# Cross-attention scores for the exponentials in 64-row halves, and an order written piece by piece

## The chip, the cores and the metric

The kernel runs on one core of one Trainium2 chip. The metric is the device time of one execution in microseconds (us). Times of both kernels are medians of several executions. One execution of the kernel before was also profiled, and all the rows below come from it.

## What is computed

Two transformer blocks follow one another on x (4 batches of 512 rows, 256 channels, fp32), with a context of 64 rows of 192 channels for each batch. All softmaxes have 16 heads of 16 channels.

```
block 0:  x = x + attn(LN1(x), LN2(ctx)) @ Wproj + bproj          # cross-attention
          x = x + gelu(LN3(x) @ W1 + b1) @ W2 + b2                # hidden width 1024
block 1:  x = x + attn(LN1(x), LN1(x)) @ o1.T + o1_b              # self-attention, 512 keys
          x = x + attn(LN2(x), ctx) @ o2.T + o2_b                 # cross-attention, 64 keys
          h, g = split(LN3(x) @ ff1.T + ff1_b);  x = x + (h * gelu(g)) @ ff2.T + ff2_b
attn(q, kv) = softmax(q k^T / sqrt(16)) v, head by head
```

The weights of block 1 are first rounded to 8-bit integers with one scale for each tensor, which the kernel works out itself from each weight's largest and smallest element.

## The kernel before

Nothing loops over batches in a fixed order. `graph()` lists the whole program as about 2000 tasks, each with its engine, an assumed duration, what it depends on, and which of the 8 PSUM banks it takes and gives back. `order()` goes through them once, as the program is built, and its answer is the order of instructions on each engine. At run time each engine follows its list and waits on semaphores, so an engine whose next instruction can't start holds all that stands behind it. In the kernel before, `order()` always takes the task with the smallest start, corrected by the length of what follows it (`LEAN`) and by a number from the table `SHIFT`, which has one number for each kind of task and batch. Where it expects TensorE (PE) to be free for more than 0.59 us (`WARM_FROM`), it puts a group of dummy products `ident @ ident` there, line 1112 (`warm`), whose result nobody reads. An fp32 product stands twice in the trace, so 160 dummies are 320 records.

Names: `xa` is the cross-attention of block 0, `sa` and `xb` are the two attentions of block 1; `b` is the batch. In `sa`, a `max` task makes scores for two heads in two banks (L1199) and VectorE (DVE) reduces them to row maxima (L1607). After these are transposed, written out and read back as two more rows of the query's operand, an `exp` task makes the scores again, transposed and with the maximum already taken off (L1241), and ScalarE (ACT) takes their exponentials out of the two banks in one instruction (L1478). A `val` task multiplies by the values (L1279).

In a cross-attention, `max` works with 64 of the 128 rows of PE's array for each matmul (L1214, two matmuls side by side on rows 0 to 63 and 64 to 127). Its maxima are split into two parts (`neg`, DVE, L1640 and L1643, two instructions each), and transposed (L1230). Then come the scores for the exponentials, which this change is about: for each of the two halves `m` of the heads, one PE task with 12 matmuls of 512 columns (L1256), 4 of them side by side, each on 32 rows of the array, and 4 that add the maximum (L1260, `sel` picks its rows). It takes four banks at once. Two exponentials of ACT follow for each half (L1478), and the product with the values (`val`, L1294).

Between the two blocks the weights of the feed-forward of block 1 are loaded in six pieces (`raw`, tensor `raw1b`, SyncE's queue), and DVE takes the maximum and minimum of each (`stats`, L1699 and L1700).

Of the kernel before, what the change touches and what calls it, by code (L numbers as in the profile page):

```python
# [86 lines left out]

PE_LAT, ACT_LAT, DVE_LAT, POOL_LAT = 0.2, 0.2, 0.15, 0.2
# [18 lines left out]
def graph():  # L107
# [85 lines left out]
    def outputs(inst, b, last, take=()):  # L193
        w = {"xa": "proj", "sa": "o1", "xb": "o2"}[inst]
        for t in range(T):
            st = f"out1:{inst}:{t}"
            add(PE, st, b, 4 * TR, PE_LAT, last + ([(PE, f"out1:{inst}:0", b)] if t else []), claim=[(st, b)], take=take if t == 0 else [],
# [15 lines left out]
    def self_attention(b, low):  # L213
# [20 lines left out]
        for qd in range(4):  # L234
            for hp in (2 * qd, 2 * qd + 1):
                for t in range(T):
                    st = f"max:sa:{hp}:{t}"
                    m, h2 = hp // 4, hp % 4 // 2
                    add(PE, st, b, 0.33, PE_LAT, [(SP_, f"qr:sa:{m}:{h2}", b), (SP_, f"kr:sa:{m}:{h2}", b)],
# [11 lines left out]
        for i, (qd, kt) in enumerate(units):  # L251
            for jp in range(2):
                st = f"exp:sa:{qd}:{kt}:{jp}"
                add(PE, st, b, 0.33, PE_LAT, [(SP_, f"negr:sa:{qd}", b)] + ([previous] if previous else []) +
# [7 lines left out]
            add(PE, st, b, 0.95, PE_LAT,  # L262
# [7 lines left out]
    def cross_attention(inst, b, low):  # L270
# [8 lines left out]
        for m in range(F):  # L279
            for t2 in range(2):  # L280
                st = f"max:{inst}:{m}:{t2}"
                add(PE, st, b, 0.8, PE_LAT, [(DVE_, f"ql:{inst}:{m}", b), (POOL_, f"ck:{inst}", b)],
                    claim=[(st, b, 0), (st, b, 1)])
                add(DVE_, st, b, WIDE_MAX, DVE_LAT, [(PE, st, b)], free=[(st, b, 0), (st, b, 1)])
        st = f"neg:{inst}"
        add(DVE_, st, b, 0.6, DVE_LAT, [(DVE_, f"max:{inst}:{m}:{t2}", b) for m in range(F) for t2 in range(2)], take=["neghl"])
# [3 lines left out]
        for m in range(F):  # L290
            both = [f"exp:{inst}:{u}:0:0" for u in (2 * m, 2 * m + 1)]
            step = add(PE, both[0], b, 1.1, PE_LAT, [(ACT_, f"neg:{inst}", b)] + ([(PE, f"exp:{inst}:0:0:0", b)] if m else []),
                       claim=[(st, b, i) for st in both for i in range(2)], take=[] if m else ["arena"],
                       give=[("neg", inst, b, 0)] if m == F - 1 else [])
            for st in both:
                previous = add(ACT_, st, b, WIDE_EXP, ACT_LAT, [step] + ([previous] if previous else
                               [lo_of["proj"]] if inst == "xa" else []), free=[(st, b, 0), (st, b, 1)], take=["probs"] * 2)
            st = f"val:{inst}:{m}:0"
            add(PE, st, b, 0.95, PE_LAT, [previous] + ([(PE, f"val:{inst}:{m - 1}:0", b)] if m else
                                                       [(ACT_, f"cv:{inst}", b)]),  # L300
# [1508 lines left out]
```

## Time and profile before

| | |
|---|---|
| median of 3 executions | 660.96 us (659.8 to 664.13) |
| the profiled execution, device time | 659.68 us |
| its span, first to last instruction | 656.8 us |
| busy, share of the span: PE, DVE, ACT, POOL | 94%, 75%, 60%, 26% |
| dummy products on PE | 160 in 38 groups, 47.9 us busy |

The device time of the profiled execution is 2.9 us above its span, and 1.3 us below the median. An engine is busy while an instruction of it is under way; for PE this holds the dummies, and the time that a matmul waits inside the array. Of two matmuls in a row the second starts before the first has ended, so the distance from start to start says what one costs.

### The profile page before, as it was taken

To read this page: it belongs to the slowest core of one execution; us is meant where nothing else is said; L and a number is where in the kernel's file an instruction comes from. 1 tells how busy PE (TensorE), PEld (TensorE's weight loads), DVE (VectorE), ACT (ScalarE), POOL (GpSimd) and SP (SyncE) were. 2 spreads that over 40 slices of the span, in tenths; PEclk is the share of its full clock that TensorE was granted. 3 is DMA by queue.
4 is the path that set the end of the run, shared out by engine and by line. 5 is a ranking of instruction groups with operands and counts; after the bars stand their busy time and mean duration, and the time that the engine had idled before them with its cause. 6 is when DMAs were issued, how large, how long until landed. Compare 5 with 4: busy or idle time off the path is not lost.

```text
span 656.8 us, 12058 instructions
## 1 busy us (share of the span) xinstructions
PE 618.5 (94%) x4444; PEld 432.0 (66%) x4444; DVE 494.2 (75%) x894; ACT 393.8 (60%) x543; POOL 168.9 (26%) x196
## 2 busy tenths in 40 slices
PE   6899999899999998889889899999999989999997
PEld 6778789789876662345333345788877434787886
DVE  5999966956677978897987855667779893685754
ACT  2774754676637446758565689764643688538452
POOL 4813257643202000015890012122300020112200
PEclk7999999999999998989998999999999999999999
DMA  7331000000472238402830000000185100000000
GB/s 248 118 103 49 8 1 9 7 2 11 148 195 48 99 111 240 131 8 97 205 88 3 4 4 1 1 1 1 37 239 146 34 4 3 1 1 1 1 33 32
DMA packets 21376, 40.68 MB, mean 62 GB/s; under 512 B 2656, under 2 KB 8448, under 8 KB 21056
## 3 DMA queue, kind: packets, MB, share of 16 engines
q1 hardware_dynamic: 21320, 39.91, 20.9%
q8 instruction: 37, 0.61, 0.4%
q14 instruction: 19, 0.16, 0.1%
HBM read 24.93 MB, written 14.97 MB: 61 GB/s over the span
## 4 chain that ended last, share of the span: by engine, by line
PE 75%; DVE 16%; issue 4%; ACT 2%; DMA 2%; SPq 1%; POOL 0%; DVEq 0%; ACTq 0%
PE banks L1094 28%; PE banks L1355 12%; DVE negmax L1607 8%; PE banks L1279 6%; PE banks L1112 5%; PE banks L1199 4%; PE banks L1241 4%; PE banks L1164 3%; PE banks L1305 3%; PE banks L1214 3%; PE banks L1294 2%; DMA raw1b<-in_w_dram 1%; PE banks L1256 1%; PE banks L1314 1%; DVE negmax L1612 1%
## 5 line engine op out<-in xcount | busy, mean ns | idle before, releaser
L1478 ACT ACTIVATE probs<-banks 128x1024 f32<-128x1024 f32 x160 | 155.2, 1025 | 50.3 <-PE banks L1241 42.2
L1607 DVE TENSOR_REDUCE negmax<-banks 128x2 f32<-128x1024 f32 x128 | 151.1, 1219 | 24.1 <-PE banks L1199 23.9
L1059 POOL TENSOR_TENSOR x<-x,rows 128x256 f32<-128x256 f32 x80 | 62.7, 817 | 66.7 <-DVE rowz L1574 66.7
L1038 POOL TENSOR_SCALAR vareps<-meanvar 128x4 f32<-128x4 f32 x20 | 5.2, 258 | 274.1 <-DVE meanvar L1566 273.6
L1279 PE MATMUL banks<-probs,vx 128*32 128x512 f32 x512 | 73.3, 648 | 0.1
L1688 DVE TENSOR_TENSOR hid_lo<-hid,hid_hi 128x512 fp32r<-128x512 f32 x64 | 45.9, 717 | 34.8 <-ACT hid_hi L1508 34.4
L1199 PE MATMUL banks<-k_stack,q_stack 48*128 48x512 f32 x256 | 58.5, 477 | 9.0 <-DVE negmax L1607 5.1
L1241 PEld LDWEIGHTS banks<-q_stack,k_stack 50*128 50x128 f32 x256 | 24.2, 191 | 59.5 <-issue 57.8
L1241 PE MATMUL banks<-q_stack,k_stack 50*128 50x512 f32 x256 | 56.0, 478 | 6.3 <-ACT probs L1478 3.3
L1508 ACT CAST hid_hi<-hid 128x512 fp32r<-128x512 f32 x64 | 39.7, 620 | 30.1 <-DVE hid L1681 29.2
L1094 PE MATMUL banks<-hiT,wn_b 128*128 128x512 f32 x128 | 51.3, 401 | 0.1
L1199 PEld LDWEIGHTS banks<-k_stack,q_stack 48*128 48x128 f32 x256 | 24.7, 189 | 40.3 <-issue 36.2
L1094 PE MATMUL banks<-loT,wn_b 128*128 128x512 f32 x128 | 50.5, 395 | 0.0
L1112 PE MATMUL banks<-ident 128*128 128x128 f32 x320 | 47.9, 299 | 1.5 <-POOL ident L1026 1.5
L1500 ACT ACTIVATE hid<-banks,vec 128x512 f32<-128x512 f32 x32 | 22.0, 689 | 43.3 <-PE banks L1094 43.2
L1112 PEld LDWEIGHTS banks<-ident 128*128 128x128 f32 x320 | 43.2, 210 | 6.8 <-issue 4.4
L1612 DVE TENSOR_REDUCE negmax<-banks 128x16 f32<-128x1024 f32 x32 | 37.6, 1216 | 10.7 <-PE banks L1214 10.5
L1409 ACT ACTIVATE full_t<-banks,vec 128x512 f32<-128x512 f32 x40 | 30.5, 775 | 17.7 <-PE banks L1164 17.6
L1355 PE MATMUL banks<-w_mlp_hi,hid_hi 128*128 128x256 f32 x128 | 37.4, 293 | 0.9 <-ACT probs L1478 0.9
L1580 DVE TENSOR_TENSOR loT<-full_t,hiT 128x512 fp32r<-128x512 f32 x40 | 30.6, 789 | 9.7 <-ACT hiT L1415 9.6
L1574 DVE TENSOR_SCALAR rowz<-x,meanvar,rstd 128x256 f32<-128x256 f32 x80 | 30.4, 444 | 8.1 <-POOL rstd L1041 6.4
L1503 ACT ACTIVATE hid<-banks,vec,qs 128x512 f32<-128x512 f32 x32 | 24.9, 777 | 19.0 <-PE banks L1094 19.0
(186 smaller groups left out, 1402.8 us busy)
## 6 DMA issues: line engine op xcount, KB each, us to landing
q_stack<-q_sa SPq DMA_DIRECT2D x32, 192.0 KB, 4.4
k_stack<-k_sa SPq DMA_DIRECT2D x32, 192.0 KB, 4.4
k_sa<-k_parts SPq DMA_DIRECT2D x8, 512.0 KB, 3.2
q_sa<-qx_rows SPq DMA_DIRECT2D x8, 512.0 KB, 3.1
raw1b<-in_w_dram SPq DMA_DIRECT2D x6, 512.0 KB, 4.6
x<-in_x_dram SPq DMA_DIRECT2D x4, 512.0 KB, 7.2
raw<-in_w_dram SPq DMA_DIRECT2D x2, 1024.0 KB, 9.8
raw1a<-in_w_dram SPq DMA_DIRECT2D x8, 256.0 KB, 2.8
```

The costliest lines, as they stand in the source:

```text
L1059: nc.gpsimd.tensor_tensor(xs[b][:, t, :], xs[b][:, t, :], rows[:, r, :], ALU.add).then_inc(S(f"biased{b}"), 1)
L1094: last = nc.tensor.matmul(out_, lhs, rhs, start=(i == 0), stop=(i == len(pairs) - 1))
L1112: nc.tensor.matmul(o[:, 0:128], ident[:], ident[:], start=True, stop=True)
L1199: mm = nc.tensor.matmul(o[:, par, :], q_stack[b % 2][r:r + 3 * HD, hp, t * 128:t * 128 + 128], k_stack[b % 2][r:r + 3 * HD, hp, :], start= ...
L1241: mm = nc.tensor.matmul(o[:, par, :], k_stack[b % 2][r:r + 3 * HD + 2, hp, kt * 128:kt * 128 + 128], q_stack[b % 2][r:r + 3 * HD + 2, hp, ...
L1279: mm = nc.tensor.matmul(bank(pv)[VW * j:VW * j + VW, :], vx[b % 2][:, kt, h * VS:h * VS + VW], probs[:, (first + j) % NP, :], start=(kt == ...
L1355: mm = nc.tensor.matmul(o, a_, w_, start=(m == 0 and i == 0 and t % 2 == 0), stop=(m == M - 1 and i == len(ps_) - 1), skip_group_check=True)
L1478: nc.scalar.activation(probs[:, first % NP:first % NP + 2, :], o, ACT.Exp, scale=SCALE).then_inc(release((st, b)), 1)
L1508: nc.scalar.copy(hid_hi[:, m % 2, :], hid[work(LNS[int(name[-1])][-1], b)][:, m % 2, :]).then_inc(S("hid_hi"), 1)
L1607: nc.vector.tensor_reduce(negmax[b][:, t, c:c + 3:2], o, AX.X, ALU.max, negate=True).then_inc(release((st, b)), 1)
L1612: nc.vector.tensor_reduce(negmax[b][:, 2 * t2:2 * t2 + 2, :].rearrange("p i (r c) -> p r i c", r=2)[:, :, :, 4 * m:4 * m + 4], o.rearrange ...
L1688: nc.vector.tensor_tensor(hid_lo[w][:, m % 2, :], hid[w][:, m % 2, :], hid_hi[:, m % 2, :], ALU.subtract).then_inc(S("hid_lo"), 1)
```

## The change

1. The scores for the exponentials of a cross-attention become four tasks instead of two. Each has 6 matmuls and 2 that add the maximum, two of them side by side on 64 rows each, and takes two banks. The number of matmuls (16 for each half of the heads, 32 for each cross-attention) stays. ACT's exponentials stay as they are. To make this fit, the columns of the weights for queries and keys are put into another order on the host, `sel` and `picks` are made twice as wide, and `neg` needs one copy and one subtraction on DVE instead of two and two.
2. `order()` no longer weighs starts. Each task has a number of its own in the table `PLACE`, and of the tasks that are ready the one with the smallest number is next, engine by engine. The assumed durations change as well: 0.235 us for a pair of 64-row matmuls instead of 0.33, and 0.19 us (`RETILE`) where PE changes the way the array is cut.

```diff
-        for m in range(F):
-            both = [f"exp:{inst}:{u}:0:0" for u in (2 * m, 2 * m + 1)]
-            step = add(PE, both[0], b, 1.1, PE_LAT, [(ACT_, f"neg:{inst}", b)] + ([(PE, f"exp:{inst}:0:0:0", b)] if m else []),
-                       claim=[(st, b, i) for st in both for i in range(2)], take=[] if m else ["arena"],
-                       give=[("neg", inst, b, 0)] if m == F - 1 else [])
+        for u in range(4):
+            st = f"exp:{inst}:{u}:0:0"
+            add(PE, st, b, 0.93, PE_LAT, [(ACT_, f"neg:{inst}", b)] + ([previous] if previous else []),
+                claim=[(st, b, 0), (st, b, 1)], take=["arena"] if not previous else [],
+                give=[("neg", inst, b, 0)] if u == 3 else [])
...
+RETILE, PAIR, VAL = 0.19, 0.235, 0.88
...
-        for k, at in ready.items():
-            eng = k[0]
+        for k in sorted(ready, key=place.get):
+            eng, at = k[0], ready[k]
...
-            start = max(at + lead, engine[eng])
+            start = max(at + lead, engine[eng] + (RETILE if eng == PE and tiles != tiling(k[1]) else 0.0))
...
-            rank = (start - LEAN * (tail[k] / 100.0) + PUSH.get(k, 0.0), -tail[k])
-            if best is None or rank < best[0]:
-                best = (rank, start, k, got)
+            best = (start, k, got)
+            break
...
-        "exp:xb": (-232.397, 1.367, 0, -2.492), "ext": (-0.825, 0, 0, 0), "gate": (-1.186, 0.118, -25.651, -5.614),
+        ("ck:xa", 0): (29,),
+        ("ck:xa", 1): (85,),
...
                         for n, (ql, kl) in enumerate(((0, 0), (1, 0), (0, 1))):
-                            for g in range(4):
-                                p_, a_ = slice(32 * g, 32 * g + 32), g % 2 * 128
-                                nc.tensor.matmul(o[g // 2][:, g % 2, :], kcb[b % 2][p_, m, kl, a_:a_ + 128], qx[p_, ql, :],
-                                                 start=(n == 0), stop=False, tile_position=(32 * g, 0))
-                        for g in range(4):
-                            p_ = slice(32 * g, 32 * g + 32)
-                            mm = nc.tensor.matmul(o[g // 2][:, g % 2, :], sel[p_, m, :], negT[slot][p_, :], start=False,
-                                                  stop=True, tile_position=(32 * g, 0))
+                            for r in range(2):
+                                nc.tensor.matmul(o[:, r, :], kcb[b % 2][p_[r], m, kl, i * 128:i * 128 + 128],
+                                                 qx[p_[r], ql, :], start=(n == 0), stop=False,
+                                                 tile_position=(64 * r, 0))
+                        for r in range(2):
+                            mm = nc.tensor.matmul(o[:, r, :], sel[p_[r], qd, :], negT[slot][p_[r], :], start=False,
+                                                  stop=True, tile_position=(64 * r, 0))
...
-                    for g in range(2):
-                        nc.vector.tensor_copy(cols[:, 0, g], nm[:, g]).then_inc(S("neghl_hi"), 1)
-                    dve.wait_ge(S("neghl_hi"), 2 * i + 2)
-                    for g in range(2):
-                        ins = nc.vector.tensor_tensor(cols[:, 1, g], nm[:, g], cols[:, 0, g], ALU.subtract)
-                    ins.then_inc(S("neghl"), 1)
+                    nc.vector.tensor_copy(cols[:, :, 0:8], nm).then_inc(S("neghl_hi"), 1)
+                    dve.wait_ge(S("neghl_hi"), i + 1)
+                    nc.vector.tensor_tensor(cols[:, :, 8:16], nm, cols[:, :, 0:8], ALU.subtract).then_inc(S("neghl"), 1)
```

The new table keeps the large sequence: block 0 for the four batches, the self-attentions of batches 0, 1 and 2 one after the other over their end, the cross-attentions and feed-forwards of batches 0 and 1, then the self-attention of batch 3, and the rest. Within it nearly every piece stands elsewhere. Counted over the whole list of PE, there are 25 groups of dummies with 115 products instead of 38 with 160 (28 of the 115 stand before the first projection of the queries, of the 160 it was 26), and 290 neighbours that cut the array differently instead of 333.

Three places follow. On PE, the scores of batch 1 of `xa` stand as follows before (L1112 is a dummy group, L1214 the `max` scores of batch 2, L1294 its product with the values).

```order
L1230 MATMUL banks<-ident,neghl 128x128 x4
L1122 MATMUL banks<-ident,ctx_z 96x128 x2
L1112 MATMUL banks<-ident 128x128 x3
L1256 MATMUL banks<-qx_rows_64,kcb_74 128x512 x12
L1260 MATMUL banks<-negT_82,sel 128x512 x4
L1256 MATMUL banks<-qx_hi_65,kcb_74 128x512 x12
L1260 MATMUL banks<-negT_82,sel 128x512 x4
L1214 MATMUL banks<-kcb_73,qx_rows_56 128x256 x24
```

Now the same place reads (L1654 is the output projection of batch 0, L1815 and L1819 are the scores, L1774 the `max` scores of batch 2).

```order
L1654 MATMUL banks<-w_att_lo,hiT_147 128x256
L1815 MATMUL banks<-qx_rows_64,kcb_74 128x512 x6
L1819 MATMUL banks<-negT_82,sel 128x512 x2
L1815 MATMUL banks<-qx_rows_64,kcb_74 128x512 x6
L1819 MATMUL banks<-negT_82,sel 128x512 x2
L1815 MATMUL banks<-qx_hi_65,kcb_74 128x512 x6
L1819 MATMUL banks<-negT_82,sel 128x512 x2
L1815 MATMUL banks<-qx_hi_65,kcb_74 128x512 x6
L1819 MATMUL banks<-negT_82,sel 128x512 x2
L1774 MATMUL banks<-kcb_73,qx_hi_57 128x256 x24
```

The dummies ahead of the scores are gone, the output projection stands there instead, and the scores pass into the next `max` without another cut of the array between them.

On DVE, the second place is where the first pieces of `raw1b` are reduced between the maxima of `sa` (L1607 for batch 1, `negmax_114`). Before:

```order
L1626 TENSOR_TENSOR neg_cols<-negmax_113,neg_cols 128x8x2
L1699 TENSOR_REDUCE ext<-raw1b 128x1
L1700 TENSOR_REDUCE ext<-raw1b 128x1
L1607 TENSOR_REDUCE negmax_114<-banks 128x2 x2
L1699 TENSOR_REDUCE ext<-raw1b 128x1
L1700 TENSOR_REDUCE ext<-raw1b 128x1
L1607 TENSOR_REDUCE negmax_114<-banks 128x2 x2
```

Now (L2252 and L2253 are the reductions of `raw1b`, L2163 the maxima, L2156 the low part of the queries):

```order
L2163 TENSOR_REDUCE negmax_114<-banks 128x2
L2252 TENSOR_REDUCE ext<-raw1b 128x1
L2253 TENSOR_REDUCE ext<-raw1b 128x1
L2163 TENSOR_REDUCE negmax_114<-banks 128x2 x2
L2156 SCALAR_TENSOR_TENSOR qx_rows_64<-banks,prods,qx_rows_64 128x512
L2163 TENSOR_REDUCE negmax_114<-banks 128x2 x2
L2252 TENSOR_REDUCE ext<-raw1b 128x1
L2253 TENSOR_REDUCE ext<-raw1b 128x1
L2163 TENSOR_REDUCE negmax_114<-banks 128x2 x2
L2252 TENSOR_REDUCE ext<-raw1b 128x1
L2253 TENSOR_REDUCE ext<-raw1b 128x1
L2252 TENSOR_REDUCE ext<-raw1b 128x1
```

Four maxima and one other instruction stand between the first and the second piece instead of two maxima; the third and fourth piece now stand back to back. On SyncE's queue the load of the second piece has moved up from behind four loads of `q_stack` and `k_stack` to behind the write of one piece of `k`.

The third place is DVE's list near the start, where the first low part of a query (`qx_rows_145`) is made; `rowz` is the normalised x of a batch. Before:

```order
L1535 BN_STATS ctx_six<-ctx_rows_93 128x6
L1537 BN_AGGR ctx_mv<-ctx_six 128x2
L1574 TENSOR_SCALAR rowz_53<-x_51,meanvar_100,rstd_108 128x256 x4
L1598 TENSOR_TENSOR qx_rows_145<-banks,qx_rows_145 128x512
L1530 TENSOR_TENSOR w_att_lo<-raw_127,w_att_hi 128x512
```

Now:

```order
L2130 TENSOR_SCALAR rowz_53<-x_51,meanvar_100,rstd_108 128x256 x4
L2107 TENSOR_TENSOR kc<-banks,kc 128x128
L2119 BN_STATS six_97<-x_52 128x6 x4
L2122 BN_AGGR meanvar_101<-six_97 128x2 x4
L2154 TENSOR_TENSOR qx_rows_145<-banks,qx_rows_145 128x512
L2136 TENSOR_TENSOR loT_67<-full_t_68,hiT_66 128x512
```

The normalisation of batch 2 stood right ahead of the query's low part; now it stands five rows up, ahead of the keys.

## Rows read from the trace of the kernel before

**Rows 1.** The page: span, and busy time of each engine.

```profile
span 656.8 us, 12058 instructions
PE 618.5 (94%) x4444; PEld 432.0 (66%) x4444; DVE 494.2 (75%) x894; ACT 393.8 (60%) x543; POOL 168.9 (26%) x196
```

**Rows 2.** Busy time of each engine by stretch; PEclk is the granted clock.

```profile
21.00:240.00 219.00, 211.30 (x1631) 171.22 (x1630) 172.11 (x331) 127.17 (x196) 77.95 (x88) 1.00 0.19 55
240.00:400.00 160.00, 146.10 (x887) 62.84 (x887) 129.03 (x199) 108.39 (x131) 45.91 (x44) 0.94 0.32 86
```

**Rows 3.** The dummies' line alone, by stretch, PE first.

```profile
0.00:21.00 21.00, 10.63 (x52) 10.36 (x52) 0.84 0.81 279
21.00:240.00 219.00, 10.11 (x72) 8.67 (x70) 1.00 0.19 55
...
sum 656.80, PE 47.90 PEld 43.24; mean PE 6.84 PEld 6.18
```

**Rows 4.** Timeline of PE: the scores of batch 1 of xa.

```profile
60.21 0.96 PE L1256 MATMUL banks<-qx_rows,kcb 32*128 32x512 f32 x12
61.01 0.40 PE L1260 MATMUL banks<-negT,sel 32*128 32x512 f32 x4
61.24 0.85 PE L1256 MATMUL banks<-qx_hi,kcb 32*128 32x512 f32 x12
61.93 0.39 PE L1260 MATMUL banks<-negT,sel 32*128 32x512 f32 x4
```

**Rows 5.** Timeline of PE: whole-array matmuls and a change of cut.

```profile
41.58 0.40 PE L1094 MATMUL banks<-hiT,w_att_hi 128*128 128x512 f32 x1
41.81 0.39 PE L1094 MATMUL banks<-loT,w_att_hi 128*128 128x512 f32 x1
42.05 0.40 PE L1094 MATMUL banks<-hiT,w_att_lo 128*128 128x512 f32 x1
42.37 1.95 PE L1294 MATMUL banks<-probs,vc 64*32 64x512 f32 x32
44.25 0.50 PE L1094 MATMUL banks<-hiT,w_att_hi 128*128 128x512 f32 x1
44.59 0.39 PE L1094 MATMUL banks<-loT,w_att_hi 128*128 128x512 f32 x1
```

**Rows 6.** Timeline of PE: two separate pairs of 64-row matmuls.

```profile
206.28 0.74 PE L1241 MATMUL banks<-q_stack,k_stack 50*128 50x512 f32 x4
206.95 0.38 PE L1355 MATMUL banks<-w_mlp_hi,hid_hi 128*128 128x256 f32 x1
```

**Rows 7.** Timeline of PE: the last cross-attention, where PE waits for ACT.

```profile
590.85 0.42 PE L1260 MATMUL banks<-negT,sel 32*128 32x512 f32 x4
592.47 1.09 PE L1294 MATMUL banks<-probs,vc 64*32 64x512 f32 x16 [1.20 <-ACT probs L1478]
```

**Rows 8.** Timeline of all engines there: ACT's four exponentials.

```profile
590.39 3.77 ACT L1478 ACTIVATE probs<-banks 128x1024 f32<-128x1024 f32 x4 [1.46 <-PE banks L1260]
```

**Rows 9.** Timeline of DVE and PE, from 254 us: a wait for raw1b.

```profile
254.98 1.22 DVE L1699 TENSOR_REDUCE ext<-raw1b 128x1 f32<-128x1024 f32 x1 [2.03 <-DMA raw1b<-in_w_dram]
256.12 1.21 DVE L1700 TENSOR_REDUCE ext<-raw1b 128x1 f32<-128x1024 f32 x1
257.24 1.22 DVE L1607 TENSOR_REDUCE negmax<-banks 128x2 f32<-128x1024 f32 x1
...
258.60 0.49 PE L1199 MATMUL banks<-k_stack,q_stack 48*128 48x512 f32 x2 [2.27 <-DVE negmax L1607]
259.03 1.94 PE L1279 MATMUL banks<-probs,vx 128*32 128x512 f32 x8
...
262.47 1.06 PE L1279 MATMUL banks<-probs,vx 128*32 128x512 f32 x8
```

**Rows 10.** Stretches in the self-attentions, with the granted clock.

```profile
259.00:262.40 3.40, 3.40 (x16) 1.03 (x14) 3.27 (x3) 0.67 (x1) 0.00 (x0) 0.50 0.74 249
344.30:351.20 6.90, 6.90 (x30) 2.23 (x30) 3.05 (x3) 2.75 (x4) 0.81 (x2) 0.51 0.02 5
```

**Rows 11.** Timeline of DVE and PE near the start.

```profile
23.93 2.82 DVE L1574 TENSOR_SCALAR rowz<-x,meanvar,rstd 128x256 f32<-128x256 f32 x4 [0.70 <-POOL rstd L1041]
26.68 0.68 DVE L1598 TENSOR_TENSOR qx_rows<-banks,qx_rows 128x512 fp32r<-128x512 f32 x1
...
27.41 1.68 PE L1214 MATMUL banks<-kcb,qx_rows 64*128 64x256 f32 x24 [2.09 <-DVE qx_rows L1598]
```

**Rows 12.** Groups by line: DVE's two steps of neg.

```profile
L1643 DVE TENSOR_TENSOR neghl<-negmax,neghl 128x32 fp32r<-128x32 f32 x16 | 3.1, 237 | 0.3
L1640 DVE CAST neghl<-negmax 128x32 fp32r<-128x32 f32 x16 | 2.1, 178 | 0.2
```

More of the change, by code:

```diff
@@ L85, in after, with tiling @@
         self.tasks[key][2] += deps
+def tiling(st):
+    name, *rest = st.split(":")
+    if name in ("max", "exp"):
+        return "rows64" if rest[0] == "sa" else "rows64" if name == "max" else "rows64"
+    if name == "val":
+        return "cols32" if rest[0] == "sa" else "rows64 cols32"
+    return "whole"
+RETILE, PAIR, VAL = 0.19, 0.235, 0.88
 PE_LAT, ACT_LAT, DVE_LAT, POOL_LAT = 0.2, 0.2, 0.15, 0.2
@@ L285, in cross_attention @@
         st = f"neg:{inst}"
-        add(DVE_, st, b, 0.6, DVE_LAT, [(DVE_, f"max:{inst}:{m}:{t2}", b) for m in range(F) for t2 in range(2)], take=["neghl"])
+        add(DVE_, st, b, 0.35, DVE_LAT, [(DVE_, f"max:{inst}:{m}:{t2}", b) for m in range(F) for t2 in range(2)], take=["neghl"])
         add(PE, st, b, 4 * TR, PE_LAT, [(DVE_, st, b)], claim=[(st, b)], give=["neghl"])
@@ L352, with order @@
 ONLY = {("work", "sa"): (0, 1), ("work", "xb"): (0, 1)}
-LEAN = 0.213
-def order(tasks):
+def order(tasks, place):
     after, missing = {k: [] for k in tasks}, {}
@@ L381, in order @@
     slots = {}
-    out, table = [], None
+    out, table, tiles = [], None, None
     def places(x_):
@@ L446, in order @@
         del ready[k]
+        if eng == PE:
+            tiles = tiling(st)
         if eng == ACT_:
@@ L581, with places @@
-ORDER, WHERE, END = order(TASKS)
+def places(tasks):
+    seen, place = {}, {}
+    for eng, st, b in tasks:
+        kind = ":".join(x_ for x_ in st.split(":") if not x_.isdigit())
+        n = seen.get((eng, kind, b), 0)
+        seen[eng, kind, b] = n + 1
+        place[eng, st, b] = PLACE[eng][kind, b][n]
+    return place
+ORDER, WHERE, END = order(TASKS, places(TASKS))
 def mine(eng):
@@ L638, in prob_tiles @@
         _, inst, qd, kt, jp = st.split(":")
-        if inst != "sa":
-            tiles[(f"exp:{inst}:{int(qd) + 1}:0:0", b)] = at + 2
         tiles[(st, b)] = at
-        for i in range(2 if inst == "sa" else 4):
+        for i in range(2):
             user[at + i] = (f"val:{inst}:{qd}:{kt}" if inst == "sa" else f"val:{inst}:{int(qd) // 2}:0", b)
-        at += 2 if inst == "sa" else 4
-        if inst != "sa" and qd == "2":
+        at += 2
+        if inst != "sa" and qd == "3":
             for m in range(F):
```

607 lines of the change are left out of this document (519 added, 88 removed), and 172 rows, old and new, of tables (PLACE, SHIFT).

## Prediction, before the changed kernel was run

> **What bounds the kernel now.** I read the page first. PE is busy for 618.5 of 656.8 us, DVE for 494.2, ACT for 393.8 [rows 1], so work added to PE costs its length unless it falls into a hole of PE. Are there holes? The busy time holds 47.9 us of dummies, and the dummies stand where the order expected PE to wait [rows 3]. With the 38.3 us in which PE is plainly idle, about 86 us are not needed for the result. The view by stretch says where: from 21 to 240 us PE is busy for 211.3 of 219 us, 10.1 us of it dummies; from 240 to 400 us, in the self-attentions of batches 0 to 2, it is idle for 13.9 of 160 us while DVE works for 129.0, and the granted clock averages 0.94 [rows 2, 3]. The change therefore has two sides: it makes PE's necessary work longer, and it has a chance at the 86 us.
>
> **The scores.** A half of the heads now takes 1.03 us, from the start at 60.21 to that of the next half at 61.24, and the next half follows without a gap [rows 4]. It is four rounds of four matmuls side by side, 0.258 us a round. After the change the same 16 matmuls are eight rounds of two. What does a round of two cost? No row shows eight of them on one chain. From below, a whole-array matmul of 512 columns costs 0.23 us from start to start (41.58, 41.81) [rows 5]. From above, two pairs of 64-row matmuls that are claimed and signalled apart took 0.67 us up to the next matmul, 0.335 each [rows 6]. I take 0.258, the round of the same 512 columns with the boundary between pieces in it: a piece of four rounds costs 1.03 us, four pieces 4.12 us, where two halves cost 2.06. That is 2.06 us more for each of the 8 cross-attentions, 1.6 by the lower bound, 3.3 by the upper.
>
> The Trainium skill, TensorE: Matmul & The Clock Gate, section Part 3: Packing small matmuls, gives 3.07 times the speed for four 32-row tiles at 512 columns. The rows give 4 x 0.23 / 0.258 = 3.6 times; the measurement decides. By the page a half would have cost 1.20 us before, and the eight cross-attentions would lose about 3 us less.
>
> Where does it lie on the path? In the last cross-attention PE waits 1.20 us for the exponentials, and ACT needs 3.77 us for four of them [rows 7, 8]; four pieces of 1.03 us run almost beside that, and I cost them at nothing (if that cover fails, 2 us more). In the other seven, PE has work of other batches queued behind the scores, so there I charge the full length: **+14.4 us** (11 to 23). Holes that the pieces fill are counted with the dummies below. Taking two banks instead of four is worth nothing by itself: in the rows of batch 1 the second half starts as the first ends [rows 4].
>
> **Cuts of the array.** 333 neighbours on PE's list cut the array differently before, 290 do now; part of this is that 64-row scores stand next to 64-row `max` scores. From the last whole-array matmul at 42.05 to the column-cut `val` at 42.37 are 0.32 us where 0.23 is usual, and the first whole-array matmul after it takes 0.34 [rows 5]. So a switch costs 0.09 to 0.11 us, and 43 of them give **-4.3 us**. The Trainium skill, TensorEngine Tiling (Array Packing), Key Properties, says that changing the mode drains the engine. A full drain would cost what overlaps otherwise, 0.40 less 0.23 us, and by that the term would be -7.3; the rows show only a part of it.
>
> **Dummies.** Up to 21 us 26 of them stood in the list (52 records, two for each), now 28 do. The wait there is for loads, so I count nothing. Outside, 134 took 47.9 less 10.6 = 37.3 us, 0.278 each [rows 3]; now 87 stand there, so **-13.1 us**, if the holes are gone and not only unfilled. They are mostly in block 0, where the longer scores and the output projection of another batch now stand in their place. If all the holes stay, this term is 0. I take the full value, since the holes that were filled with dummies and those now filled with scores are the same ones.
>
> **The first pieces of raw1b.** At 254.98 DVE has waited 2.03 us for the second piece; behind it in its queue is a maximum of batch 1, and PE waits 2.27 us for the bank that this maximum frees [rows 9]. Directly after that the granted clock stands at half, 1.2 GHz, for 3.4 us: the `val` of 259.03 takes 1.94 us, the one of 262.47 takes 1.06 [rows 9, 10]. In the new order four maxima of 1.2 us and one other instruction lie between the two pieces instead of two maxima, at least 2.4 us more for the load, which also is issued earlier. The wait should go, and with it the fall of the clock, which costs at most half of the 3.4 us (the `val` alone 0.88); I take 1.5: 2.27 + 1.5 = **-3.8 us**. In turn the third and fourth piece stand back to back, 4 x 1.21 us on DVE, with PE's `max` scores and then ACT's exponentials behind; where a load is late there, up to the same 3.8 us come back.
>
> **The clock elsewhere.** The clock is at half in other stretches of the self-attentions too, the longest 6.9 us from 344.3 on [rows 10]. PE is busy throughout, so a stretch costs up to half its length. In the new list max and exp pairs alternate more (two exps in a row 30 times instead of 54), which should shorten PE's waits. I take two stretches of 3.4 us as saved, less what PE would have waited anyway: **-2.8 us**, between 0 and -8.
>
> **The start.** At 25.3 us PE has done its projections and waits 2.09 us for the first low part of a query. DVE makes it only after a normalisation of batch 2 that waited 0.70 and took 2.82 us [rows 11]. That normalisation now stands further ahead, and behind the query part stand others: **-2.1 us**. The new first rows of DVE wait for the loads of x of batches 1 and 2, which could take it back.
>
> **Maxima.** `neg` has two instructions less on DVE, 0.178 + 0.237 = 0.42 us [rows 12], against a little more length of the ones left. DVE has room in most places; only the last cross-attention hangs on it: **-0.4 us**.
>
> **Sum.** 659.7 + 14.4 - 4.3 - 13.1 - 3.8 - 2.8 - 0.4 - 2.1 = 647.6 us for an execution like the profiled one. The median lies 1.3 us above that execution, which gives **649 us**.
>
> **Rivals.**
>
> *The holes only move.* From 240 to 400 us DVE works 129 of 160 us [rows 2], and its length, with ACT's, sets when banks come free; a new order can put PE's waits elsewhere without making them fewer. Then none of the 13.1, 3.8, 2.8 and 2.1 us is gained, PE stands idle where the dummies were, and the scores are a plain addition: 647.6 + 21.8 + 1.3 = 671 us, slower. It decides from the point where more than 12.1 of these 21.8 us come back. For it: the order follows assumed durations, and the wait for raw1b shows that they can miss. Against it: the two waits that I followed have a cause in the order of DVE that is gone. Chance 0.15.
>
> *A round of two costs what a separate pair costs.* With 0.335 us a round the scores cost 3.3 us more each instead of 2.06, over seven 8.4 us: 657 us, within 1%. For it: the pairs of 64-row matmuls of 512 columns in the rows go at that distance. Against it: those wait for banks and semaphores at each pair, the scores only once in four rounds. Chance 0.2.
>
> *More holes close than I can name.* Half of PE's 13.9 idle us between 240 and 400 us, and one more long stretch at half clock, would give 10 us more: 639 us. For it: nearly every piece has moved, and I followed only three places. Against it: the same DVE work remains. Chance 0.2.
>
> **How the numbers follow.** The forecast gets 0.45, with a range of its own of 643 to 656 from the bounds of the scores and of the clock. About 1% of 661 us, 6.6 us, is what a measurement can tell from no change: faster ends at 654.4, slower begins at 667.6. Faster: about 0.37 of the forecast's 0.45, nearly all of the third rival and a little of the second, 0.58. Slower: most of the first rival and the upper end of the second, 0.13. The rest is 0.29. The range of 637 to 665 takes in the forecast, the second rival, most of the third, and a first rival that is half true.
>
> **What would show it.** Each of the 32 pieces should take 0.95 to 1.1 us from first to next start. The dummies should be near 35 us in all. PE should have no wait of over 1 us for a maximum near 255 us, and no wait for the first low part of a query. The half-clock stretches between 240 and 400 us should number four or fewer. I am wrong if the pieces take 1.3 us, if PE's plainly idle time rises by what the dummies lost, or if DVE waits longer for raw1b than the 2.03 us before.

## Result and the profile after

The changed kernel takes **638.52 us** in the median of 4 runs (634.86 to 640.22), the kernel before 661.46 in the median of 4 (659.8 to 664.13). The ratio is 0.964, with an interval from 0.959 to 0.970: 3.6% faster, some 24 us. The prediction was 649 us, with a range of 637 to 665; the time is that of the third rival, 639. All ratios here are estimates from the undisturbed runs alone, so that they can differ a little from a quotient of medians; 1% is 6.6 us.

The page of the changed kernel, its span and the busy time of the engines, to be held against [rows 1]:

```profile
span 635.7 us, 11890 instructions
PE 606.5 (95%) x4354; PEld 430.7 (68%) x4354; DVE 494.9 (78%) x878; ACT 395.0 (62%) x543; POOL 174.3 (27%) x196
```

The span is 21.1 us shorter; PE's busy time is only 12.0 us less, and that of DVE and ACT is the same within 1.2. The view by stretch, as [rows 2] (busy us of PE, PEld, DVE, ACT, POOL, then the granted clock, DMA share and GB/s):

```profile
21.00:240.00 219.00, 215.33 (x1611) 171.99 (x1609) 176.01 (x331) 132.20 (x201) 82.99 (x88) 1.00 0.20 56
240.00:400.00 160.00, 153.81 (x1102) 76.91 (x1100) 137.67 (x217) 123.30 (x151) 41.27 (x40) 0.99 0.30 86
```

From 240 to 400 us PE now idles 6.2 us instead of 13.9, its clock is at 0.99 instead of 0.94, and it does 1102 matmuls there instead of 887. The dummies, as [rows 3]:

```profile
0.00:21.00 21.00, 10.11 (x56) 9.93 (x56) 0.92 0.84 284
21.00:240.00 219.00, 1.44 (x10) 1.27 (x10) 1.00 0.20 56
...
sum 640.00, PE 34.07 PEld 31.31; mean PE 8.52 PEld 7.83
```

They take 13.8 us less, 8.7 of it between 21 and 240 us. The scores of batch 1 of the first cross-attention in PE's timeline (start, length, engine, line, operation), as [rows 4]:

```profile
58.40 0.96 PE L1815 MATMUL banks<-qx_rows,kcb 64*128 64x512 f32 x6
59.20 0.39 PE L1819 MATMUL banks<-negT,sel 64*128 64x512 f32 x2
59.43 0.85 PE L1815 MATMUL banks<-qx_rows,kcb 64*128 64x512 f32 x6
...
60.35 0.84 PE L1815 MATMUL banks<-qx_hi,kcb 64*128 64x512 f32 x6
...
61.25 0.84 PE L1815 MATMUL banks<-qx_hi,kcb 64*128 64x512 f32 x6
61.93 0.39 PE L1819 MATMUL banks<-negT,sel 64*128 64x512 f32 x2
62.16 0.52 PE L1774 MATMUL banks<-kcb,qx_hi 64*128 64x256 f32 x6
```

Four pieces take 1.03, 0.92, 0.90 and 0.91 us up to the next start, 3.76 in all, where [rows 4] show 1.03 for one of the two halves. Over the eight cross-attentions a piece takes 0.90 to 1.04.

**One stretch, cut by tasks.** Block 0 ends and the self-attentions of batches 0 to 2 begin with the first value products of batch 0, at 238.16 us before and 229.77 after; the scores of the second cross-attention of batch 0 start at 410.73 and 384.58. Between these two points both kernels do the same work on PE but for five small tasks (260 tasks before and 263 after): four have moved in and one has moved out, some 3.7 us more by their lengths in the kernel before. The view by stretch over the three parts, of the kernel before:

```profile
21.00:238.20 217.20, 209.50 (x1622) 170.50 (x1622) 170.31 (x329) 126.51 (x195) 77.95 (x88) 1.00 0.19 56
238.20:410.70 172.50, 158.43 (x984) 69.12 (x982) 136.77 (x211) 118.36 (x143) 47.09 (x45) 0.94 0.30 80
410.70:652.30 241.60, 235.15 (x1762) 177.51 (x1758) 171.73 (x310) 140.54 (x193) 33.73 (x44) 1.00 0.12 34
```

and of the changed kernel:

```profile
21.00:229.80 208.80, 205.13 (x1545) 166.54 (x1543) 169.10 (x320) 124.55 (x192) 79.93 (x85) 1.00 0.18 50
229.80:384.60 154.80, 148.78 (x1013) 70.43 (x1014) 135.60 (x212) 122.31 (x148) 41.44 (x41) 0.99 0.35 100
384.60:630.80 246.20, 237.10 (x1718) 178.83 (x1714) 174.12 (x301) 140.35 (x191) 42.68 (x51) 0.99 0.12 33
```

The first part became 8.4 us shorter, the middle 17.7, the last 4.6 longer. The middle can be taken apart: PE idled 172.5 - 158.43 = 14.1 us and now idles 6.0. Of what is left, if a stretch at half clock does half of its time's work, the mean clock of 0.94 cost 0.06 x 172.5 = 10.4 us, that of 0.99 costs 1.5 (each good to 0.9, as the clock is rounded). Busy time at full clock is then 148.1 and 147.2 us, nearly the same. **By this count 8.1 of the 17.7 us are waits and 8.8 the clock.**

The clock's part is less sure than it looks, and rather an upper figure. The tasks that moved in should have made the busy time at full clock 3.7 us longer, not 0.9 shorter; what saved that is not shown, and a price of the clock that is too high would look the same. And the executions of the kernel before differ in their clock: over the 45 that ran beside the experiments below, the mean granted clock of the span goes from 0.958 to 0.981, with 0.972 as the mean, and the longer spans go with the lower clock. The 15 at the highest clock (0.977) have a mean span of 659.1 us, the 7 at the lowest (0.964) 664.1. By the rule above the lower clock should cost 8.8 us between these two groups; their spans differ by 5.0.

The profiled execution of the kernel before, at 0.978, is one of the better ones; the changed kernel has 0.987 to 0.994 in its four. So a difference of 0.02 or 0.03 in the clock of one stretch, between one execution of one kernel and one of another, says little by itself; below, the mean clock of all executions of a kernel stands beside it.

### The profile page after: what moved, and what is told of

Its sections match the earlier page's. It is cut to its first block, busy times and chain, and to the rows that moved or that the text cites. A ratio compares the mean times of both kernels' runs of the same rounds, so it can differ in the third digit from the quotient of the medians.

```text
span 635.7 us, 11890 instructions
## 1 busy us (share of the span) xinstructions
PE 606.5 (95%) x4354; PEld 430.7 (68%) x4354; DVE 494.9 (78%) x878; ACT 395.0 (62%) x543; POOL 174.3 (27%) x196
## 4 chain that ended last, share of the span: by engine, by line
PE 73%; DVE 15%; DMA 4%; issue 3%; SPq 2%; POOL 2%; ACT 2%; DVEq 0%; POOLq 0%; ACTq 0%
PE banks L1654 24%; PE banks L1911 11%; PE banks L1835 7%; DVE negmax L2163 6%; PE banks L1801 5%; PE banks L1759 5%; PE banks L1774 4%; PE banks L1815 3%; PE banks L1861 3%; PE banks L1724 3%; PE banks L1672 3%; DVE rowz L2130 2%; PE banks L1870 2%; PE banks L1850 1%; DMA q_sa<-qx_rows 1%
## 5 line engine op out<-in xcount | busy, mean ns | idle before, releaser
L2034 ACT ACTIVATE probs<-banks 128x1024 f32<-128x1024 f32 x160 | 157.3, 1026 | 41.5 <-PE banks L1801 26.9
L2163 DVE TENSOR_REDUCE negmax<-banks 128x2 f32<-128x1024 f32 x128 | 151.2, 1218 | 12.1 <-PE banks L1759 11.0
L2241 DVE TENSOR_TENSOR hid_lo<-hid,hid_hi 128x512 fp32r<-128x512 f32 x64 | 47.4, 741 | 38.3 <-ACT hid_hi L2064 38.0
L1835 PE MATMUL banks<-probs,vx 128*32 128x512 f32 x512 | 68.7, 613 | 0.1
L1759 PE MATMUL banks<-k_stack,q_stack 48*128 48x512 f32 x256 | 55.2, 456 | 5.7 <-issue 2.8
L1654 PE MATMUL banks<-hiT,wn_b 128*128 128x512 f32 x128 | 51.0, 399 | 0.1
L1654 PE MATMUL banks<-loT,wn_b 128*128 128x512 f32 x128 | 50.5, 395 | 0.0
L2168 DVE TENSOR_REDUCE negmax<-banks 128x16 f32<-128x1024 f32 x32 | 38.0, 1218 | 12.4 <-PE banks L1774 12.4
L2130 DVE TENSOR_SCALAR rowz<-x,meanvar,rstd 128x256 f32<-128x256 f32 x80 | 33.3, 478 | 9.7 <-POOL rstd L1601 7.8
L2059 ACT ACTIVATE hid<-banks,vec,qs 128x512 f32<-128x512 f32 x32 | 24.8, 778 | 21.5 <-PE banks L1654 21.4
L1911 PE MATMUL banks<-w_mlp_hi,hid_lo 128*128 128x256 f32 x128 | 35.9, 280 | 0.0
L1911 PE MATMUL banks<-w_mlp_lo,hid_hi 128*128 128x256 f32 x128 | 35.7, 279 | 0.0
L1672 PE MATMUL banks<-ident 128*128 128x128 f32 x230 | 34.1, 300 | 1.6 <-POOL ident L1586 1.6
```

Of the source, the lines that this page charges most:

```text
L1654: last = nc.tensor.matmul(out_, lhs, rhs, start=(i == 0), stop=(i == len(pairs) - 1))
L1672: nc.tensor.matmul(o[:, 0:128], ident[:], ident[:], start=True, stop=True)
L1759: mm = nc.tensor.matmul(o[:, par, :], q_stack[b % 2][r:r + 3 * HD, hp, t * 128:t * 128 + 128], k_stack[b % 2][r:r + 3 * HD, hp, :], start= ...
L1835: mm = nc.tensor.matmul(bank(pv)[VW * j:VW * j + VW, :], vx[b % 2][:, kt, h * VS:h * VS + VW], probs[:, (first + j) % NP, :], start=(kt == ...
L1911: mm = nc.tensor.matmul(o, a_, w_, start=(m == 0 and i == 0 and t % 2 == 0), stop=(m == M - 1 and i == len(ps_) - 1), skip_group_check=True)
L2034: nc.scalar.activation(probs[:, first % NP:first % NP + 2, :], o, ACT.Exp, scale=SCALE).then_inc(release((st, b)), 1)
```

## Experiments

Theory A: the new order brings the whole gain, by closing PE's waits and keeping its clock up, most of it in the self-attentions of batches 0 to 2; the scores are a price. Its rivals say that the scores gain (B) or are free (C), that the gain lies ahead of the self-attentions (D) or behind them (D2), or that it is the shorter sum of the dummies (E). F to I are about single terms and stand with their runs.

**1. Scores or order?** scores_alone keeps the order of the kernel before on every engine and takes the new scores; order_alone takes the new order and keeps the scores of before. The loop of the scores in the one:

```diff
-for n, (ql, kl) in enumerate(((0, 0), (1, 0), (0, 1))):
-    for g in range(4):
-        p_, a_ = slice(32 * g, 32 * g + 32), g % 2 * 128
+for i in range(2):
+    for n, (ql, kl) in enumerate(((0, 0), (1, 0), (0, 1))):
+        for r in range(2):        # p_[r]: rows 64 r to 64 r + 63
```

and the place of a half in the other (that of the first of its two pieces):

```diff
-place[eng, st, b] = PLACE[eng][kind, b][n]
+place[eng, st, b] = PLACE[eng][kind, b][2 * n if eng == "pe" and kind.startswith("exp:x") else n]
```

> The scores of the cross-attentions in 64-row halves, two banks signalled at a time, in the order of the kernel before on every engine. Theory A (the longer scores cost their length, the new order brings the gain): 661.5 + 10 to 14 = 671 to 676 us. Rival B (the 64-row scores gain by themselves, through fewer changes of the array's cut and banks that come free earlier): 655 us or less. Rival C (the longer scores lie in holes of PE and cost nothing): 659 to 664 us.

> The order of the changed kernel on every engine, with the scores of the kernel before (32-row rounds, four banks at once). Theory A: the gain of the order without the price of the scores, 638.5 - 10 = 628 us, 624 to 632. Rival B (the order works only with pieces of two banks, since a half that claims four banks must wait for them): 640 us or more. Rival C (the longer scores lie in holes and cost nothing): 636 to 640 us.

Measured: scores_alone 673.23 us, ratio 1.013 (1.008 to 1.018), +8.5 us, a little below the 10 to 14 of theory A. order_alone 636.8 us, ratio 0.959 (0.954 to 0.963), -27.5 us; theory A had 624 to 632, the time is that of rival C. The order is the gain and the scores are a loss; rival B falls. But the loss is not the same in both orders: on top of the new order the scores cost 0.6 us by the spans (635.7 and 635.1) and between nothing and 8 us by the ratios, whose intervals overlap. order_alone by stretch, all of PE and then the dummies alone:

```profile
21.00:231.00 210.00, 205.71 (x1593) 166.57 (x1591) 169.47 (x327) 124.58 (x192) 79.83 (x84) 1.00 0.18 50
231.00:387.30 156.30, 149.37 (x1011) 70.86 (x1010) 136.09 (x214) 122.46 (x148) 41.41 (x41) 0.99 0.35 99
387.30:630.20 242.90, 233.87 (x1744) 175.91 (x1742) 174.34 (x307) 140.18 (x191) 42.65 (x51) 1.00 0.11 34
```

```profile
21.00:231.00 210.00, 8.73 (x62) 7.61 (x62) 1.00 0.18 50
...
387.30:630.20 242.90, 26.00 (x188) 23.01 (x188) 1.00 0.11 34
```

In its first part PE does 205.71 - 8.73 = 197.0 us of work beside the dummies; the changed kernel does 205.13 - 1.44 = 203.7 there, 6.7 more for four longer cross-attentions, with 7.3 us fewer dummies, and the part is no longer (208.8 against 210.0). In the last part it is 215.3 against 207.9, 7.4 more, of which 1.7 are half of the 3.4 us at half clock at 489 us, so 5.7, with 4.2 fewer dummies (26.00 and 21.81), and this part is 3.3 us longer, which for one execution each is within what four of a kernel differ by (5 us). So in the new order the scores stand where dummies would. Rival C is right for the first part; theory A may hold for a part of the last.

**2. Where in the order?** Three kernels with the new scores take the list of the one order up to a task and the rest from the other: head_new has the new order up to the first value products of the self-attention of batch 0, head_old from there on, mid_new only from there to the second cross-attention of batch 0. As a pseudo-diff of the places:

```diff
-PLACE = before                       # 64-row scores, as scores_alone
+PLACE = after[:val] + before[rest]   # head_new
+PLACE = before[:val] + after[rest]   # head_old
+PLACE = before[:val] + after[:exp_xb] + before[rest]   # mid_new
```

> 64-row scores throughout; the order of the changed kernel up to the first value products of the self-attention of batch 0 (230 us), that of the kernel before from there on. Theory A (8 us of the gain come before that point, some 19 us in the self-attentions behind it): 661.5 - 8 + 4 for the four longer scores that follow = 657 us, 654 to 661. Rival D (the gain is made in the part before, and the rest only keeps it): 640 to 648 us.

> 64-row scores throughout; the order of the kernel before up to the first value products of the self-attention of batch 0, that of the changed kernel from there on. Theory A: 661.5 + 5 for the four longer scores ahead of that point - 19 + 5 behind it = 652 us, 647 to 656. Rival D (the gain is made in the part before): 661 us or more.

> 64-row scores throughout; the order of the kernel before up to the first value products of the self-attention of batch 0, that of the changed kernel from there to the first exponentials of the second cross-attention of batch 0, and that of the kernel before behind them. Theory A (22 us of the gain come from the self-attentions of batches 0 to 2): 673 - 22 = 651 us, 647 to 656, with the granted clock of 240 to 400 us at 0.98 or more. Rival D2 (the order behind them, self-attention of batch 3 and the last cross-attentions, brings half of it): 660 to 664 us.

Measured: head_new 660.97 us, ratio 0.995 (0.992 to 0.998); head_old 650.97, 0.979 (0.976 to 0.982); mid_new 651.79, 0.982 (0.979 to 0.986). Against scores_alone (1.013) the first part of the new order is worth 1.8% or 12 us, the middle 3.1% or 20, and all behind the first part 3.4%. The pieces add up: 1.8 + 3.4 = 5.2%, and the whole order is worth 1.013 - 0.964 = 4.9% on top of the same scores. Theory A holds, rivals D and D2 fall. The middle of scores_alone and of mid_new, the same tasks but one in the two orders:

```profile
243.30:420.10 176.80, 162.61 (x986) 70.76 (x984) 137.19 (x209) 118.68 (x143) 47.02 (x45) 0.91 0.30 78
```

```profile
244.80:398.90 154.10, 147.57 (x1019) 70.87 (x1020) 135.72 (x209) 119.92 (x144) 39.36 (x39) 1.00 0.33 90
```

PE's idle time goes from 14.2 to 6.5 us, the clock's cost, by the count above, from 0.09 x 176.8 = 15.9 us to nothing; busy time at full clock is 146.7 and 147.6 us, so that here the count closes. Over all executions the mean clock is 0.972 for scores_alone and 0.975 for head_new, and 0.989 for both head_old and mid_new: the clock, too, comes back with the order of the middle.

**3. Are the dummies worth anything?** Both kernels without their dummies behind 21 us:

```diff
-if eng == PE and start - engine[PE] > WARM_FROM:
+if eng == PE and start - engine[PE] > WARM_FROM and start < 21.0:
```

> The kernel before without the dummies behind 21 us (134 groups, 37 us of PE's busy time). Theory A (the dummies stand in holes, and cost nothing as long as the hole is there; the new order gained because the holes closed): 658 to 668 us, PE's plainly idle time up by about 30 us, and slower than before where the clock falls more often. Rival E (the dummies take the place of useful work; the gain of the changed kernel is their shorter sum): 637 to 650 us.

> The changed kernel without the dummies behind 21 us. Theory A: 636 to 644 us, as the changed kernel, with PE idle where they stood. Rival E: 620 to 632 us.

Measured: before_no_dummies 665.57 us, ratio 1.003 (0.999 to 1.006); after_no_dummies 644.44, 0.970 (0.964 to 0.976), no faster than the changed kernel's 0.964. Theory A holds, though the second time lies 0.4 us above its range, and rival E falls: the 134 products (the expectation calls them groups), 37 us of PE's busy time, taken away shorten nothing. Cleanest is the first part, where the clock stays at 1.00; in before_no_dummies it takes 217.5 us against 217.2, without 10.1 us of dummies:

```profile
21.00:238.50 217.50, 202.48 (x1549) 162.72 (x1547) 169.18 (x329) 126.34 (x195) 79.22 (x88) 1.00 0.19 56
```

What the dummies hold up is the clock: its mean over all executions is 0.961 without them and 0.971 with them in the kernel before, 0.974 and 0.990 in the changed one. after_no_dummies by stretch:

```profile
229.60:387.30 157.70, 150.83 (x1007) 70.73 (x1008) 135.81 (x212) 122.62 (x148) 41.34 (x41) 0.97 0.35 98
387.30:639.70 252.40, 229.91 (x1558) 167.97 (x1554) 174.09 (x301) 140.84 (x191) 42.68 (x51) 0.95 0.12 32
```

Without 21.81 us of dummies the last part is 6.2 us longer in this execution, with the clock at 0.95 instead of 0.99. In the time of the whole kernel that is not clear of the noise: the two ratios' intervals overlap.

**4. The wait for raw1b, and the fall of the clock behind it.** raw1b_later sets DVE's second and third reduction of raw1b back behind two more maxima; gaps_filled puts dummies into holes of the kernel before.

```diff
+later(DVE_, "stats:9", 0, 2)     # raw1b_later: two places down on DVE's list
+later(DVE_, "stats:10", 0, 2)
```

```diff
-if eng == PE and start - engine[PE] > WARM_FROM:
+if eng == PE and (start - engine[PE] > WARM_FROM or k in FILL):   # gaps_filled
+    # FILL: 8 ahead of max:sa:0:3 of batch 1, 1 ahead of neg:sa:3 of batch 1, ...
```

> The kernel before, with the second and the third reduction of raw1b on DVE set back behind two more maxima each; nothing else is moved. By the prediction's term the wait of 2.03 us on DVE, PE's 2.27 us behind it and the fall of the clock at 259 us go: 661.5 - 3.8 = 657.7 us, 655 to 660. Rival F (the hole at that place is filled again by what is late next, on ACT or DVE): 660 to 664 us.

> The kernel before with 12 dummies more, in the five of its holes between 238 and 411 us at which a bank is free, eight of them in the hole of 2.27 us ahead of the fall of the clock at 259 us, one ahead of that at 327 us. If the clock falls because of these holes, two stretches of 3.4 us at half clock go and the waits stay: 661.5 - 2 x 1.7 = 658 us, 655.5 to 660.5. Rival (other holes bring the clock down, or the waits grow by what the clock gives): 660.5 to 665 us, with as much half clock as before.

Measured: raw1b_later 662.05 us, ratio 0.998 (0.994 to 1.001), -1.5 us with an interval from -3.7 to +0.7, where 3.8 were expected. The waits are gone. What stays is a wait for ACT that stood behind them in the kernel before:

```profile
265.17 0.73 PE L1199 MATMUL banks<-k_stack,q_stack 48*128 48x512 f32 x4 [0.86 <-ACT probs L1478]
```

In the profiled execution of raw1b_later the clock falls behind that one instead. PE's timeline, and the half-clock stretch and the middle in the view by stretch:

```profile
261.38 0.74 PE L1210 MATMUL banks<-k_stack,q_stack 48*128 48x512 f32 x4 [0.80 <-ACT probs L1489]
...
265.63 1.93 PE L1290 MATMUL banks<-probs,vx 128*32 128x512 f32 x8
```

```profile
262.40:269.20 6.80, 6.80 (x24) 2.53 (x28) 6.77 (x9) 2.18 (x4) 0.00 (x0) 0.50 0.34 112
238.00:410.90 172.90, 161.26 (x984) 70.44 (x982) 137.12 (x211) 118.67 (x143) 47.14 (x45) 0.92 0.31 80
```

In the middle PE idles 11.6 us instead of 14.1. The clock costs 13.8 us instead of 10.4 here, but the mean clock of all ten executions is 0.971, as that of the 19 of the kernel before beside them. So one wait of 2.27 us less has left the clock, on the average, where it was; what came is the wait or less. Rival F is nearer.

gaps_filled took 664.0 us, ratio 1.001 (0.997 to 1.004), and tells little, since the edit missed its aim: the free bank that the eight dummies got is one that the late maximum frees, so they waited themselves.

```profile
258.76 3.59 PE L1133 MATMUL banks<-ident 128*128 128x128 f32 x16 [2.31 <-DVE negmax L1628]
262.28 0.54 PE L1220 MATMUL banks<-k_stack,q_stack 48*128 48x512 f32 x2
```

The hole was not filled, and whether the clock would have stayed up stays open.

**5. What in the order of the middle?** The prediction named one trait: exponential and maximum pairs alternate more. alternated brings that alone, on PE (a pseudo-diff of its list):

```diff
-val max max max exp exp exp exp max max val   # PE, pairs of sa, at one place
+val max exp max exp max exp max exp max val
```

> 64-row scores and the order of the kernel before; only on PE, between the first value products of the self-attention of batch 0 and the second cross-attention of batch 0, neighbouring exponential and maximum pairs are put in turn (47 pairs change their place among their neighbours; two exponential pairs in a row 19 times there instead of 39). DVE, GpSimd and SyncE keep their order, ScalarE swaps one pair. To be compared with scores_alone (673.2 us, 1.013 of before). Theory A2 (PE's waits and the falls of the clock there come from pairs of one kind in a row, which all wait for the same engine): half or more of the 21 us that the whole new order of this stretch brought, 652 to 663 us, with the half clock there down from 31 us to 14 or less. Rival H (the gain needs the order of DVE and ScalarE, or the other moves on PE): 668 to 677 us.

Measured: 674.28 us, ratio 1.018 (1.015 to 1.021); scores_alone had 1.013. No gain at all: theory A2 falls. Its middle:

```profile
243.30:418.40 175.10, 159.76 (x998) 71.23 (x996) 137.76 (x209) 119.11 (x143) 47.04 (x45) 0.93 0.30 79
```

PE idles 15.3 us, more than the 14.2 of scores_alone. The view of waits says for whom (waits of PE in the middle: in all, how often, the longest), of alternated and then of mid_new (L1740 are maximum pairs and L1782 exponential pairs, L1764 the transposition of the maxima; L2144 are the maxima of DVE, L2163 the splitting of the maxima, L2015 the exponentials of ACT):

```profile
PE banks L1740 <- DVE negmax L2144: 5.0, 6, 2.2
PE banks L1782 <- ACT probs L2015: 4.2, 7, 1.0
PE banks L1764 <- DVE neg_cols L2163: 2.4, 2, 1.3
```

```profile
PE banks L1782 <- DVE negmax L2144: 2.9, 6, 1.1
PE banks L1740 <- issue: 1.5, 1, 1.5
PE banks L1740 <- ACT probs L2015: 0.5, 2, 0.3
```

**6. The start.** start_new takes the new order only up to 36 us (as a pseudo-diff, `PLACE = after[:exp_xa] + before[rest]`).

> 64-row scores; the order of the changed kernel up to the first exponential scores of the first cross-attention (some 36 us), that of the kernel before from there on. To be compared with scores_alone (673.2 us, 1.013 of before). By the prediction's term for the start, 673.2 - 2.1 = 671 us. Rival I (the start only moves the wait, since the loads of that stretch set its end): 673 to 675 us. More than 5 us less would mean that the part before 230 us gains at its start.

Measured: 672.11 us, ratio 1.014 (1.011 to 1.018), against 1.013 of scores_alone: no gain that can be seen, though the wait of [rows 11] is gone. The same place in start_new:

```profile
23.14 1.09 PE L1705 MATMUL banks<-ident,rowz 128*128 128x128 f32 x8 [1.26 <-DVE rowz L2111]
...
25.99 1.63 PE L1755 MATMUL banks<-kcb,qx_rows 64*128 64x256 f32 x24
```

These scores start 1.4 us earlier than in [rows 11], but that is no lead: six products of the projection that stood ahead of them stand behind them now (27.55 to 29.14 us), and PE has waited 1.26 us for a normalised x instead. The first value products of the self-attention come at 244.0 us, at 243.3 in scores_alone. Rival I is nearer, though the two intervals would hide 2 us.

**7. A version that beats both?** order_alone has the lowest ratio; order_alone_filled adds dummies in the holes of its trace (the edit of gaps_filled with another list).

> The order of the changed kernel with the scores of the kernel before, and one to six dummies in 15 holes of over 0.35 us that this kernel's trace showed. Theory A: it lies 1 to 4 us below order_alone, 633 to 636 us, by the one remaining stretch of half clock and what the dummies cost nothing. Rival E (a dummy put there delays the work behind it): 637 to 642 us.

Measured: 638.02 us, ratio 0.963 (0.960 to 0.965). The granted clock is 1.00 in all three parts, and it is no faster than order_alone (0.954 to 0.963) or the changed kernel. Rival E's time; none of the three can be told from the others.

## Why the prediction was right, and where its size was off

The direction and the range were right, the size was half: 638.5 us lies 1.5 inside the range and outside the forecast's own 643 to 656, and the range reached so low only for the third rival. By the spans, -8.4 of the first part, -17.7 of the middle and +4.6 of the last part give -21.5 of the -21.1 us. What the prediction named as signs came: 34.1 us of dummies for 35, no wait over 1 us for a maximum near 255 us, none for the first low part of a query, one stretch at half clock between 240 and 400 us for four or fewer. One sign came only in part: the pieces take 0.90 to 1.04 us instead of 0.95 to 1.1, in batch 1 three of four below it.

- **Scores, +14.4, and dummies, -13.1.** Together +1.3, and together they were right: between order_alone and the changed kernel PE's other work grows by 6.7 + 5.7 = 12.4 us, and its dummies shrink by 7.3 + 4.2 = 11.5. The reason holds too: the holes filled with dummies are those that the scores fill. The term for the dummies alone is no gain (experiment 3); it says how much of the scores is free. The piece was mis-sized a little: four take 3.76 us instead of 4.12, near the lower bound of 0.23 us a round, and far from the 0.335 of the second rival. That the dummies are "mostly in block 0" misread [rows 3]: 10.1 of the 37.3 us behind 21 us stand before 240 us, and 26.2 behind 410. It did no harm, since 8.7 us of those in block 0 went.
- **Cuts, -4.3.** No run isolates them. order_alone has the scores of before and 303 neighbours that cut the array differently, 30 fewer than before. Its work beside the dummies is 197.0 instead of 199.4 us in the first part and 207.9 instead of 208.9 in the last, 3.5 us less; but the tasks that moved into the middle account for some 3.7. So these parts show no saving, and the term stays open.
- **raw1b, -3.8.** The wait is gone in the changed kernel. DVE's timeline there:

```profile
242.40 1.21 DVE L2252 TENSOR_REDUCE ext<-raw1b 128x1 f32<-128x1024 f32 x1
...
249.84 1.21 DVE L2252 TENSOR_REDUCE ext<-raw1b 128x1 f32<-128x1024 f32 x1
```

  Neither waits for its load. Alone the edit gave 1.5 us, with an interval down to -3.7; the clock fell elsewhere, as often as before on the average.
- **The clock elsewhere, -2.8.** Too small. With raw1b's 1.5 the prediction had 4.3 us; the middle gained 8.8 by the count above, an upper figure, so up to 7.3 without that stretch, at the far end of the bounds of 0 to 8. Two stretches at half clock are left behind 21 us, as [rows 10]:

```profile
267.10:270.50 3.40, 3.40 (x16) 1.03 (x14) 2.79 (x4) 0.77 (x1) 0.00 (x0) 0.50 0.43 110
489.00:492.40 3.40, 3.40 (x16) 1.66 (x18) 3.27 (x6) 1.53 (x4) 0.00 (x0) 0.50 0.02 5
```

  The Trainium skill, TensorE: Matmul & The Clock Gate, section A second HAM failure mode: psum-queue depth-cycling, tells of a kernel that cycles through banks, whose short idle times between groups of matmuls let the clock swing. The trace agrees: in the middle of the kernel before each fall stands right behind waits of PE for DVE or ACT, of 0.2 to 2.3 us each, and the clock's cost falls with the waits (14.1 us idle and 10.4 of clock, 6.0 and 1.5). By raw1b_later the two are not tied one to one: one wait less, and the same mean clock of 0.971.
- **PE's other waits in the middle.** This term was missing. The prediction counted 2.27 us; 8.1 went. The step that was too small is "I followed only three places": the likeliest case priced what had a name, and left the rest to the third rival, which said half of PE's 13.9 idle us and one more stretch at half clock, 639 us. That is what came, 7.7 us of it between 240 and 400 us: by that rival the middle is 3.8 + 2.8 + 10 = 16.6 us shorter (17.7 measured), and all else 5.5 (3.8 measured). It named no move that would do it, so that the size fits this well is in part luck. "The holes only move" did not come.
- **Start, -2.1.** The wait went, the time did not (experiment 6). The wait moved: the changed kernel waits 1.25 us for a normalised x at 23.3 us, start_new 1.26. Up to the self-attentions PE of start_new idles 223.0 - 216.2 = 6.8 us, that of scores_alone 222.3 - 216.3 = 6.0.
- **neg, -0.4.** The two steps now take 0.28 + 0.26 = 0.54 us for a cross-attention, where two pairs of [rows 12] took 0.83; what that gave the end was not measured.
- Back came 4.6 us in the last part: longer scores, fewer dummies, PE's idle time up from 6.5 to 9.1 us, and the stretch at 489 us, ahead of which PE waited 0.62 us for rows of DVE; the prediction had neither the idle time nor that stretch.

**Open.** Which moves in the middle close PE's waits. It is not the turn of pairs on PE (experiment 5). In the list of PE, the maxima are more even in the new order: where two exponential pairs stand between two value products, none, one or two maximum pairs stand there too 7, 12 and 7 times, before 13, 11 and 3 times. alternated kept the 13, 11 and 3, and also the order of DVE and ACT, which the new order changes. Neither was tried by itself.

## What to carry to other kernels

Price a new order by its budget before its places: PE's idle time and half-clock time of the stretch are the most that it can give (14.1 + 10.4 us in the middle here), and a new order of everything gave some 17 of them, far more than the few waits that one could follow by name. Dummies are no work, and here no gain in time that is clear of the noise; they mark room, and work that is put there is nearly free as long as it is the same hole. A single wait that was taken out gave less than its price twice here (1.5 of 3.8 us, and none of 2.1 that could be seen), so test it alone before adding it to a sum. And where the clock differs between executions of one kernel, read it over all of them.

## Not expected of the hardware

- One kernel, unchanged, has a mean granted clock from 0.958 to 0.981 in 45 executions, with spans from 657.2 to 665.9 us. In the profiled executions the clock of the middle is 0.94 before, 0.91 in scores_alone and 0.92 in raw1b_later, though scores_alone has the same tasks in the same order there and raw1b_later less idle time; the means over all executions, 0.972, 0.972 and 0.971, show no difference.
- Two 64-row matmuls side by side go at the pace of one whole-array matmul: 0.90 to 0.92 us for four rounds in batch 1, 0.225 to 0.23 each, against 0.23 in [rows 5]. Pieces that stand next to a task with another cut of the array take 0.99 to 1.04.
